# Sixteen-head attention in a macaron block: score and maximum buffers in PSUM regrouped, loops unrolled

### What does this kernel compute?

```python
x = x + 0.5 * _L0_ffn_ref(_layernorm(x), ...)            # routed experts, top 2 of 8
x = x + _L0_attn_ref(_layernorm(x), w_qkv, w_out, b_out) # the stage of this case
x = x + 0.5 * _L0_ffn_ref(_layernorm(x), ...)
x = x + 0.5 * _L1_ffn_ref(_layernorm(x), ...)            # low rank
x = x + _L1_attn_ref(_layernorm(x), ...)                 # one head, causal
x = x + 0.5 * _L1_ffn_ref(_layernorm(x), ...)

def _L0_attn_ref(x, w_qkv, w_out, b_out):
    ...
    q = _apply_rope(q, cos, sin)
    k = _apply_rope(k, cos, sin)
    scores = jnp.einsum('bhqd,bhkd->bhqk', q, k) / math.sqrt(D_HEAD)
    probs = jax.nn.softmax(scores, axis=-1)
    out = jnp.einsum('bhqk,bhkd->bhqd', probs, v)
    out = jnp.transpose(out, (0, 2, 1, 3)).reshape(b, t, d)
    return out @ w_out + b_out
```

### Which lines change?

The two single banks for scores and the two pairs for maxima change places: `score_ps` now has two pairs, `max_ps` two single banks. One exponential covers 128x1024, the scores of two neighbouring heads; `prob` becomes four buffers of twice the size. Row maxima are found by 64 reductions of 128x512 per batch instead of 32 of 128x1024, and their matmuls alternate between an even and an odd head. In a step the matmul for maxima comes before the scores. The last batch no longer borrows the banks for maxima for its scores. The waits on `exp_done` and `row_max_done` now reach over the border between batches. The loops of all five engines in the stage are unrolled, and some side work sits one or two steps later.

```diff
@@ -128,6 +128,12 @@
     for t in range(ways * last, n + lag):
         iteration(Unit(t // ways, t % ways, n, ways))
 
+
+
+def unrolled(iteration, lead, lag=0, n=B, ways=2):
+
+    for t in range(-lead, n + lag):
+        iteration(Unit(t // ways, t % ways, n, ways))
 
 
 def clearing(nc, cleared):
@@ -702,12 +708,12 @@
 
     STEPS = H * NT
     SETS = STEPS // 4
-    ITEMS = STEPS // 2
-    M_B, V, XT, Q, QR, K, KR = 1, 3, 6, 9, 13, 17, 21
-    NORM = (25, 28, 31, 34)
+    PAIRS = STEPS // 2
+    M_B, V, XT, Q, QR, K, KR = 1, 3, 7, 11, 15, 19, 23
+    NORM = (27, 29, 32, 35)
     M_A, BACK, PROJECT = 38, 41, 45
     TAKE, COMBINE, STATISTICS, NORMALISE = 1, 41, 45, 53
-    ROUTE_STATISTICS, ROUTE_NORMALISE, ROUTE_XT, LOGITS, COUNT, EXPONENT = 50, 57, 59, 62, 23, 5
+    ROUTE_STATISTICS, ROUTE_NORMALISE, ROUTE_XT, LOGITS, COUNT, EXPONENT = 50, 57, 59, 62, 25, 5
     with ExitStack() as ctx:
         sb = lambda n, s, d=F32: ctx.enter_context(nc.sbuf_tensor(f"{name}_{n}", s, d))
         ps = lambda n, s: ctx.enter_context(nc.psum_tensor(f"{name}_{n}", s, F32))
@@ -724,14 +730,14 @@
         vx = [sb(f"vx{k}", [P, NT, H, 32]) for k in range(2)]
         row_max = sb("row_max", [P, 2, 2, HALF, NT])
         neg_max = [sb(f"neg_max{k}", [32, P], F32R) for k in range(2)]
-        prob = [sb(f"prob{k}", [P, T]) for k in range(8)]
+        prob = [sb(f"prob{k}", [P, 2, T]) for k in range(4)]
         ot = [[sb(f"ot{k}{g}", [P, T]) for g in range(4)] for k in range(2)]
         inv_sum = sb("inv_sum", [P, NT, H])
         o = [sb(f"o{i}", [P, H, DH]) for i in range(NT)]
         oT = sb("oT", [P, T])
         y = [sb(f"y{k}", [P, NT, D]) for k in range(2)]
-        max_ps = [ps(f"max_ps{k}", [P, 2, T]) for k in range(2)]
-        score_ps = [ps(f"score_ps{k}", [P, T]) for k in range(2)]
+        max_ps = [ps(f"max_ps{k}", [P, T]) for k in range(2)]
+        score_ps = [ps(f"score_ps{k}", [P, 2, T]) for k in range(2)]
         value_ps = ps("value_ps", [P, T])
         names = ("xt_copied qk_done cos_done sin_done rope_done hi_done lo_done v_done v_copied "
                  "max_done row_max_done m_turned m_negated score_done exp_done value_done ot_copied "
@@ -765,11 +771,6 @@
             return buf[at:at + KROWS, head // 2, :]
 
 
-        def score_places(at):
-
-            return [score_ps[k][:] for k in range(2)] + [
-                max_ps[k][:, i, :] for k in range(2) for i in range(2) if not at.after(1)]
-
         with nc.Block() as block:
             @block.sync
             def _(sp):
@@ -833,7 +834,7 @@
                         sp.wait_ge(spill_done[at.par], SPILLS * (at.pair + 1))
 
                         if now := t.after(0):
-                            sp.wait_ge(score_done, now.u * STEPS + STEPS // 2)
+                            sp.wait_ge(score_done, now.u * PAIRS + PAIRS // 2)
                         expand(at, 0)
                     if at := t.after(1):
                         place_max(at, 0)
@@ -842,13 +843,13 @@
                         sp.dma_start(dst_v[at.u], y[at.par][:]).then_inc(y_stored[at.par], 16)
                     if at := t.after(2):
                         if now := t.after(0):
-                            sp.wait_ge(score_done, (now.u + 1) * STEPS)
+                            sp.wait_ge(score_done, (now.u + 1) * PAIRS)
                         expand(at, 1)
                     if at := t.after(3):
                         sp.wait_ge(norm.combined[at.par], at.pair + 1)
                         sp.dma_start(src_v[at.u], norm.x[at.par][:]).then_inc(kept[at.par], 16)
 
-                skewed(sp, iteration, lead=4, lag=1)
+                unrolled(iteration, lead=4, lag=1)
 
                 for par in range(2):
                     sp.wait_ge(y_stored[par], 16 * (B // 2))
@@ -880,14 +881,14 @@
                     if at := t.after(4):
                         norm.gather(pool, at)
 
-                skewed(pool, iteration, lead=4, lag=2)
+                unrolled(iteration, lead=4, lag=2)
 
             @block.tensor
             def _(pe):
                 def values(at, s):
 
                     g, c = s // NT, s % NT
-                    pe.wait_ge(exp_done, at.u * STEPS + 4 * s + 4)
+                    pe.wait_ge(exp_done, at.u * PAIRS + 2 * s + 2)
                     if s == 0:
                         pe.wait_ge(v_copied, at.u + 1)
                     if c == 0:
@@ -895,39 +896,39 @@
                         pe.wait_ge(ot_copied, at.u * 4 + g)
                     for j in range(4):
                         last = nc.tensor.matmul(value_ps[32 * j:32 * j + 32, :], vx[at.par][:, c, 4 * g + j, :],
-                                                prob[4 * (s % 2) + j][:], start=(c == 0), stop=(c == NT - 1))
+                                                prob[2 * (s % 2) + j // 2][:, j % 2, :], start=(c == 0), stop=(c == NT - 1))
                     last.then_inc(set_done[s % 2], 1)
 
-                def score(at, k):
-                    head, c = 4 * (k // 16) + k % 4, k // 4 % NT
-                    places = score_places(at)
-
-                    pe.wait_ge(exp_done, at.u * STEPS + max(k - len(places) + 1, 0))
-                    if k % (STEPS // 2) == 0:
-                        pe.wait_ge(m_placed[at.par][k // (STEPS // 2)], 32 * (at.pair + 1))
-                    nc.tensor.matmul(places[k % len(places)], rows(kx[at.par], head)[:, c * P:(c + 1) * P],
-                                     rows(qx[at.par], head), start=True, stop=True).then_inc(score_done, 1)
+                def score(at, n):
+
+                    slot, c = 2 * (n // 8) + n % 2, n // 2 % NT
+                    pe.wait_ge(exp_done, max(at.u * PAIRS + n - 1, 0))
+                    if n % (PAIRS // 2) == 0:
+                        pe.wait_ge(m_placed[at.par][n // (PAIRS // 2)], 32 * (at.pair + 1))
+                    for low in range(2):
+                        head = 2 * slot + low
+                        last = nc.tensor.matmul(score_ps[n % 2][:, low, :],
+                                                rows(kx[at.par], head)[:, c * P:(c + 1) * P],
+                                                rows(qx[at.par], head), start=True, stop=True)
+                    last.then_inc(score_done, 1)
 
                 def score_for_max(at, n):
-                    head = n // 2
-                    if n == 0 and isinstance(at.u, int) and at.u < 2:
+
+                    head, tile = 2 * (n // 8) + n % 2, n // 2 % NT
+                    if n == 0 and at.u < 2:
 
                         pe.wait_ge(set_up, 2)
                         pe.wait_ge(k_filled, 4)
-                        pe.wait_ge(q_filled, 2 * at.u)
-                    if n % (ITEMS // 2) == 0:
-                        pe.wait_ge(expanded[at.par][n // (ITEMS // 2)], EXPANDS * (at.pair + 1))
-
-                    pe.wait_ge(row_max_done, at.u * ITEMS + max(n - 1, 0))
-                    for i in range(2):
-                        tile = 2 * (n % 2) + i
-                        last = nc.tensor.matmul(
-                            max_ps[n % 2][:, i, :], rows(qx[at.par], head)[:, tile * P:(tile + 1) * P],
-                            rows(kx[at.par], head), start=True, stop=True)
-                    last.then_inc(max_done, 1)
+                        if at.u:
+                            pe.wait_ge(q_filled, 2)
+                    if n % (STEPS // 2) == 0:
+                        pe.wait_ge(expanded[at.par][n // (STEPS // 2)], EXPANDS * (at.pair + 1))
+                    pe.wait_ge(row_max_done, max(at.u * STEPS + n - 1, 0))
+                    nc.tensor.matmul(max_ps[n % 2][:], rows(qx[at.par], head)[:, tile * P:(tile + 1) * P],
+                                     rows(kx[at.par], head), start=True, stop=True).then_inc(max_done, 1)
 
                 def turn_max(at, half):
-                    pe.wait_ge(row_max_done, at.u * ITEMS + (half + 1) * ITEMS // 2)
+                    pe.wait_ge(row_max_done, at.u * STEPS + (half + 1) * STEPS // 2)
                     nc.tensor.transpose(misc_ps[0:32, 0:P], row_max[:, half].rearrange("p a s i -> p (a s i)"),
                                         const["ident"][:]).then_inc(m_turned, 1)
 
@@ -943,10 +944,10 @@
                                 values(prev, SETS - 1)
                             if s >= 0 and now:
                                 values(now, s)
-                        if now:
-                            score(now, k)
-                        if nxt and k % 2:
-                            score_for_max(nxt, k // 2)
+                        if nxt:
+                            score_for_max(nxt, k)
+                        if now and k % 2:
+                            score(now, k // 2)
                         if now and k == M_B:
 
                             pe.wait_ge(m_negated, now.u * 2 + 1)
@@ -1031,23 +1032,23 @@
                         if prev and k == LOGITS:
                             router.logits(pe, prev)
 
```

(33 more changed lines are left out.)

### What does the profiler show before the change?

The page is one execution under the profiler, slowest core; times in us unless marked ns, Lnnn a source line. Parts: engine busy times, 40 slices in busy tenths (PEclk is TensorE's granted clock), DMA queues, the critical chain, the costliest instruction groups (busy, mean ns, idle before and its releaser), DMA issues. The chain is left out here.

```text
span 1375.5 us, 20346 instructions
## 1 busy us (share of the span) xinstructions
PE 1000.6 (73%) x5056; PEld 563.4 (41%) x5057; DVE 808.9 (59%) x2194; ACT 584.7 (43%) x1285; POOL 415.0 (30%) x484
## 2 busy tenths in 40 slices
PE   1222999215599899989998999875399914559957
PEld 1221888102233343434433343323288802336734
DVE  4654555525748576877778767523555525537755
ACT  0002555600046454555555546562355503335446
POOL 4776000441213112333331302022720067611123
PEclk9999999656579898999899989786599956779989
DMA  2241322215333323352415150000132222311124
GB/s 77 69 143 46 100 79 85 69 57 82 80 60 79 63 68 77 73 92 67 90 49 92 48 85 16 17 24 24 52 91 82 83 75 69 79 53 55 31 74 126
DMA packets 116297, 95.71 MB, mean 70 GB/s; under 512 B 12721, under 2 KB 103985, under 8 KB 114145
## 3 DMA queue, kind: packets, MB, share of 16 engines
q1 hardware_dynamic: 106992, 76.32, 23.1%
q0 software_dynamic: 9232, 18.57, 5.2%
HBM read 54.47 MB, written 40.11 MB: 69 GB/s over the span
## 5 line engine op out<-in xcount | busy, mean ns | idle before, releaser
L1112 DVE TENSOR_REDUCE heads_row_max<-heads_max_ps 128x2 f32<-128x1024 f32 x256 | 309.9, 1221 | 175.3 <-PE heads_max_ps L924 159.6
L1048 ACT ACTIVATE heads_prob<-heads_score_ps 128x512 f32<-128x512 f32 x470 | 261.6, 600 | 272.1 <-PE heads_score_ps L908 264.5
L924 PE MATMUL heads_max_ps<-heads_kx,heads_qx 64*128 64x512 f32 x512 | 185.9, 451 | 51.2 <-DMA heads_qx<-heads_kx 40.4
L908 PE MATMUL heads_score_ps<-heads_qx,heads_kx 64*128 64x512 f32 x470 | 176.8, 521 | 34.9 <-ACT heads_prob L1048 19.9
L897 PE MATMUL heads_value_ps<-heads_prob,heads_vx 128*32 128x512 f32 x1024 | 154.4, 679 | 10.6 <-ACT heads_prob L1048 5.5
L908 PEld LDWEIGHTS heads_score_ps<-heads_qx,heads_kx 64*128 64x128 f32 x470 | 66.9, 193 | 211.1 <-ACT heads_prob L1048 129.1
L924 PEld LDWEIGHTS heads_max_ps<-heads_kx,heads_qx 64*128 64x128 f32 x512 | 97.7, 207 | 81.3 <-issue 44.0
L1784 POOL DMA_INDIRECT heads_result<-moe_a_sorted_y,heads_place x64 | 61.6, 962 | 130.3 <-DVE heads_place L1772 111.9
L1784 POOL DMA_INDIRECT ffn_a_result<-moe_b_sorted_y,ffn_a_place x64 | 63.0, 984 | 115.0 <-DVE ffn_a_place L1772 96.5
L1263 POOL DMA_INDIRECT moe_b_sorted_x<-route_xn,route_at_now x64 | 66.0, 1031 | 97.3 <-DVE route_at_now L1380 67.4
L1263 POOL DMA_INDIRECT moe_a_sorted_x<-route_xn,route_at_now x64 | 66.5, 1039 | 32.8 <-issue 18.1
(11 more groups left out here) (333 smaller groups left out, 1991.3 us busy)
## 6 DMA issues: line engine op xcount, KB each, us to landing
heads_qx<-heads_spilled SPq DMA_DIRECT2D x64, 128.0 KB, 4.2
heads_kx<-heads_spilled SPq DMA_DIRECT2D x64, 128.0 KB, 5.9
heads_spilled<-heads_hi SPq DMA_DIRECT2D x24, 256.0 KB
moe_a_expert_x<-moe_a_sorted_x SPq DMA_DIRECT2D x72, 64.0 KB, 1.8
moe_a_sorted_y<-moe_a_expert_y SPq DMA_DIRECT2D x36, 128.0 KB, 1.9
moe_b_expert_x<-moe_b_sorted_x SPq DMA_DIRECT2D x72, 64.0 KB, 1.8
moe_b_sorted_y<-moe_b_expert_y SPq DMA_DIRECT2D x36, 128.0 KB, 1.9
heads_spilled<-heads_lo SPq DMA_DIRECT2D x16, 256.0 KB
```

Of the source, the lines that this page charges most:

```text
L908: nc.tensor.matmul(places[k % len(places)], rows(kx[at.par], head)[:, c * P:(c + 1) * P], rows(qx[at.par], head), start=True, stop=True).t ...
L924: last = nc.tensor.matmul(max_ps[n % 2][:, i, :], rows(qx[at.par], head)[:, tile * P:(tile + 1) * P], rows(kx[at.par], head), start=True, ...
L1048: nc.scalar.activation(prob[k % 8][:], places[k % len(places)], ACT.Exp, scale=float(DH) ** -0.5).then_inc(exp_done, 1)
L1112: nc.vector.tensor_reduce(row_max[:, half, head % 2, head // 2 % HALF, tile:tile + 2], max_ps[n % 2][:], AX_X, ALU.max).then_inc(row_max_d ...
```

### How long did it take before?

| what | value |
|---|---|
| time, median of 3 runs | 1374.92 us (1371.67 to 1386.63) |
| span of the profiled execution | 1375.5 us |
| instructions | 20346 |
| TensorE matmul busy | 1000.6 us (73%) |
| TensorE weight load busy | 563.4 us (41%) |
| VectorE busy | 808.9 us (59%) |
| ScalarE busy | 584.7 us (43%) |
| GpSimd busy | 415.0 us (30%) |

### What happened to the run time?

Run time went up by 0.66%.

The kernel after takes 1389.12 us (1381.62 to 1395.31, 20 runs) against 1379.81 us before (1371.62 to 1388.14, 20 runs). The ratio is 1.0066, with a 95% interval of 1.0046 to 1.0086: slower by about two thirds of a per cent, where 1355 us had been forecast. The profiled execution after has a span of 1387.6 us, 12.1 us more than that of before. Each trace is one execution, and the one kept of the two-bank kernel among the experiments is a slow one (a span of 1398.7 us, where that kernel's median is 1384.2), so that only its opening, its last batch and its stretches at full clock are read.

A forecast was written before the change was run, and what follows sets the result against it. TensorE was taken to set the pace before, VectorE after. TensorE's saving of 4 to 8 us per batch, against VectorE's 5 us more, was taken to leave 8 x 2.5 = 20 us less: 1355 us, range 1318 to 1398.

The forecast's parts named there:

- I take the new batch at 63 to 64 us: Attention stage: a batch falls from 66 us to 63 to 64, so 8 x 2.5 = 20 us less.
- VectorE the pacemaker: Attention stage: VectorE sets the pace, as TensorE may run only two steps ahead instead of four during VectorE's other work.
- 530 us for eight batches, 66 us each: Base taken for the attention stage before: about 530 us for eight batches, some 66 us each, of 64 steps.
- the strongest way to the other side: Single banks make every maximum wait for a hand-over: batch 70 us, kernel 1407 us; slower by over 1% had chance 0.28.
- 13 us of other VectorE work per batch: Attention stage, slower case: VectorE's work besides the maxima, 13 us per batch, adds in full to the batch.
- TensorE sheds 4 to 8 us per batch by the order of heads: Attention stage: 32 pairs for maxima per batch fall from 0.62 towards 0.50 us or below, saving TensorE 4 to 8 us.
- VectorE pays 5 us per batch: Row maxima: 64 x 0.68 us replace 32 x 1.22, raising VectorE from 49 to 54 of a batch's 66 us.
- ScalarE is cushioned by two pairs: Exponentials: half as many, each dearer than 600 ns; two pairs of banks cushion ScalarE better, and batch-border waits vanish.
- Unrolling is worth little: Attention stage loops: unrolling takes register arithmetic out of the middle batches, for little gain.

### Why was the prediction wrong?

The forecast was 1355 us (1318 to 1398), faster by 1.4%; the time was 1389.12 us against 1379.81 before, a ratio of 1.0066 [1.0046, 1.0086]. It lies inside the range and on the other side of the time before. "Within 1%", which is what came, had been given a chance of 0.22.

**The main cause: the ring of banks between TensorE and VectorE lost half its depth.** The change gives ScalarE four banks by taking two from the row maxima. With the maxima split into reductions of 128x512 and their heads alternating, nothing else changed but the unrolling, four single banks made the kernel 1334.6 us; the same kernel with two made 1384.2 us. These 49.6 us are the price of the depth alone, at the same operations and order, and they eat what the rest of the change brings. From the kernel before to the one after the steps are: unrolling, 4.5 us less (inside the noise); split and alternating maxima over four banks, 40.7 less; two banks instead of four, 49.6 more; the score pairs and all that is left, 4.9 more (inside the noise); in all 9.3 more.

How two banks tie the engines together is seen in the stage's opening, where only maxima are found. Two steps take 1.57 us, the round trip of one bank (0.79 us of matmul at the half clock, 0.69 of reduction, 0.09 for signals), against about 1.2 us with four banks; with reductions over half the columns (part of the work left out) they take 1.31 us, shorter by just what the reduction lost. The opening is short, though, and costs only about 6 us. In the middle (the seven batches from the first exponential to the last maximum, 64 steps each) a step takes 1.12 us on average and a round trip about 1.3 us at full clock (0.50 of matmul, 0.69 of reduction, 0.09 for signals), so that two banks should do if nothing else came between. What uses up their slack, as the timeline after shows, is the other work in both queues, such as VectorE's additions of 0.68 us and the values, which hold TensorE for 1.06 us: TensorE's waits for row maxima before its matmuls grew from 3.1 to 47.8 us between 390 and 845 us, and as its queue is in order, the scores for ScalarE stand behind them.

**The step that failed** was "I take the new batch at 63 to 64 us", with the batch before at 66. It saw that TensorE may run only two steps ahead instead of four, and that VectorE's other work would then hold it up, but sized this too small: of the 4 to 8 us per batch that TensorE was to shed it let 2 to 3 come through, which leaves 1 to 6 us for the depth. Measured are 6.2 us per batch for the depth (49.6 over eight), and a middle of 73.2 us per batch after against 71.6 before. It also made VectorE the pacemaker; in the middle after, VectorE is busy 378.0 of 512.7 us and TensorE 435.9, and neither is full: the waits between them set the time. The base was wrong as well: the stage was taken as 530 us for eight batches, 66 us each, while the window from the first exponential to the last maximum is 500.9 us for seven.

The same text named the mechanism as the strongest way to the other side (a hand-over at every maximum, 70 us per batch, 4 more than before, 1407 us). It was right in kind and too large: the middle grew by 1.7 us per batch, since split maxima and the order of heads paid most of the price. (Its 13 us of other VectorE work per batch can't be worked out from its rows, which leave 10; the middle before has 12.7.)

**TensorE sheds 4 to 8 us per batch by the order of heads: right.** Pairs for maxima in different halves of the array fell from 0.62 to 0.50 and 0.40 us. Over four banks, putting the old order back made TensorE busy 38.9 us longer in the seven batches of the middle, 5.6 per batch, and the kernel 28.4 us slower, some 3.6 per batch; in the kernel after it cost 10.2 us, some 1.3 per batch. So the saving is there, but it reaches the time in full only over the deeper ring. The Trainium skill says, in "TensorEngine Tiling (Array Packing)", section "Key Properties", that tiles operate independently, so that different tiles can do their weight loads and matmuls in parallel; the traces agree, with 0.40 us for two matmuls of different halves against 0.62 for two of one half. The section "PSUM Bottleneck" of that page of the Trainium skill warns that tiling speeds TensorE up and not the emptying of PSUM. The runs bear this out where the banks are few: the faster order was worth 28.4 us over four banks and 10.2 us over two.

**VectorE pays 5 us per batch: right in sign, nearly twice too large.** In the middle it is busy 378.0 us instead of 359.4, 2.7 us per batch. Two reductions back to back take 1.29 us, not 2 x 0.68. This work isn't what made the kernel slower: with four banks VectorE did the same reductions in a kernel 3.7% faster than the one before.

**ScalarE is cushioned by two pairs: true, and not shown to be worth anything here.** TensorE's waits for exponentials, 18.1 us between 390 and 845 us before, are gone, and ScalarE is busy 259.0 us in the middle instead of 272.6. But from the kernel with two single banks for maxima (1384.2 us) to the kernel after (1389.1 us), which adds the pairs for scores, issues the maxima first in a step, moves some side work and reaches with its waits over the border between batches, the time doesn't fall; the intervals of the two ratios overlap, so that the 4.9 us aren't shown to be a loss either. The last batch did get 10.4 us shorter, but the two-bank kernel without score pairs had nearly the same, 47.7 against 44.7 us, from 55.1 before; both had the full clock there, and the kernel before had 0.81.

**Unrolling is worth little: right.** Alone it gave 0.9969 [0.9924, 1.0013].

**The part of the clock.** The 11.8 us by which the middle grew go with more time at the half clock, 105 us of it against 82; where the clock was full, the kernel after took 1.048 us per step and the one before 1.055, which is the same. Whole executions say it more weakly: among those with a granted clock of 0.855 or 0.856 over the run, four of the kernel before took 1380.6 to 1387.9 us and eight of the kernel after 1386.6 to 1389.7, some 4 us of difference instead of 9.3. The price of the depth, however, is there without the clock: at full clock a step took 1.000 us with four single banks and 1.048 in the kernel after, 21 us over 448 steps, and the two-bank kernel without score pairs took 1.086.

What stays open: the score pairs over four banks for maxima would take all eight banks and leave none for the values and the rest, so this wasn't tried. Nor is it shown why the half clock is granted for longer. The two kernels with four single banks had 42 and 41 us of it in the middle, the kernel after, with two, had 105 us, but with half of the reduction left out 57, and the kernel before, with two pairs, had 82; no run held the clock fixed.

### What carries over to other kernels?

Count PSUM banks as steps that the producer may run ahead. Before splitting or merging banks, add matmul, reduction and signals into one round trip, at the clock that the trace shows, and compare it with the number of banks times the step you hope for. Here this test alone would have passed (1.3 us against two steps of 1.12), and the cut still cost 49.6 us: so add the longest piece of other work that either engine has in its queue before you call the slack enough. In this kernel a larger instruction on ScalarE, which wasn't the limit, didn't pay for a ring cut to two. Where matmuls use 64 rows, let neighbours lie in different halves of the array: that alone was worth 28.4 us here, and 10.2 us where the ring was short.

### What did the runs show of the hardware that was not expected?

- Reductions that follow one another overlap: one 128x512 takes 0.69 us by itself and two take 1.29 us, as in this line of the kernel with four single banks:

```profile
599.69 1.29 DVE L1112 TENSOR_REDUCE heads_row_max<-heads_max_ps 128x1 f32<-128x512 f32 x2 [0.96 <-PE heads_max_ps L927]
```

- In the half-clock opening a matmul for maxima lasted 0.79 us where at full clock it lasts 0.50. Over two banks this goes straight into the beat of 1.57 us for two steps; over four it doesn't show, and the matmuls come as fast as the reductions, about 1.2 us for two.
- Whether two matmuls of different halves run side by side hangs on whether both banks are free: at full clock in the middle 306 of 422 matmuls for maxima started within 0.04 us of a neighbour with four single banks, 231 of 371 with two, and 55 of 428 with four banks and the order put back.
- Less work for TensorE doesn't mean a higher clock. It was busy 28.5 us less in the middle (from the first exponential to the last maximum) after the change, and the granted clock went from 0.92 to 0.90; with four banks it was busy 57 us less than before, in a shorter middle, and had 0.96. These are single executions: over whole runs the clock lay between 0.848 and 0.872 for the kernel before and between 0.848 and 0.864 after.
